# Cross-attention and expert layer: all Wq groups in pieces, bulk loads on ScalarE's queue, another bank for the second turn, a new order of stores and loads ahead of the shared weights

## The diff under test

The third and fourth group of Wq are loaded, cast and subtracted in four pieces each as the first two are, in two units apiece. Wk, Wv, the constants and the first two contexts are loaded by ScalarE, not SyncE. The second tile of x is turned in v_ps, without a wait for the first. xT of the first tile is cast ahead of the first piece of Wq. The last value projections and the cast of the second context come later on ScalarE and VectorE, and the last turn of queries stands ahead of the last quarter of a value projection. SyncE stores the first rows of h ahead of the shared weights, and loads one of those at each of three tiles.

```diff
@@ order on SyncE at the start of the later projection tiles (L430 on) @@
                 if i == 2:
+                    store_h(0)
                     for p in range(2):
                         sp.wait_ge(o_stored[p], 16 * 2 * B)
-                    for n in range(3):
-                        sp.dma_start(shared_raw[n][:].rearrange("p (c n) -> p c n", c=KC),
-                                     shared_w[n].rearrange("(c p) n -> p c n", p=128)).then_inc(shared_loaded[n], 16)
-                    store_h(0)
...
                 store_h(i - 1)
+                if i - 2 < 3:
+                    sp.dma_start(shared_raw[i - 2][:].rearrange("p (c n) -> p c n", c=KC),
+                                 shared_w[i - 2].rearrange("(c p) n -> p c n", p=128)).then_inc(shared_loaded[i - 2], 16)
@@ SyncE at the front @@
+            def load_wq(g):
                 for c in range(KC):
-                    sp.dma_start(stage[1][:, c * 512:(c + 1) * 512], wq[c * 128:(c + 1) * 128, q_cols(1)]).then_inc(second_loaded[c], 16)
+                    if g > 1:
+                        sp.wait_ge(w_lo, KC * (g - 2) + c + 1)
+                    sp.dma_start(stage[g % 2][:, c * 512:(c + 1) * 512], wq[c * 128:(c + 1) * 128, q_cols(g)]).then_inc(piece_loaded[g % 2][c], 16)
...
-            load_second()
+            load_wq(0)
             load_bq(0)
-            sp.wait_ge(w_lo, KC)
+            load_wq(1)
             load_wq(2)
             load_x(2)
             load_x(3)
             load_bq(1)
-            sp.wait_ge(w_lo, 2 * KC)
             load_wq(3)
...
-                if u == 4:
-                    sp.wait_ge(w_lo, 2 * KC + 1)
-                    load_kv(0, wk)
-                if u == 6:
-                    sp.wait_ge(w_lo, 2 * KC + 2)
-                    load_kv(1, wv)
-                if u == 7:
-                    load_ctx(0)
...
-                if u == 24:
-                    sp.wait_ge(ctx_lo, KT)
-                    load_ctx(1)
@@ ScalarE @@
+        def x_bank(i):
+            return v_ps if i == 1 else turn_ps
...
+            def wq_high(g, pieces):
+                for c in pieces:
+                    act.wait_ge(piece_loaded[g % 2][c], 16 * (g // 2 + 1))
+                    nc.scalar.copy(wq_part[0][:, c, q_cols(g)], stage[g % 2][:, c * 512:(c + 1) * 512]).then_inc(w_hi, 1)
+
+            def load_kv(n, w):
+                act.wait_ge(w_lo, KC * (n + 3))
+                act.dma_start(stage[n][:].rearrange("p (c n) -> p c n", c=KC),
+                              w.rearrange("(c p) n -> p c n", p=128)).then_inc(stage_loaded[n], 16)
...
-            first_high(0)
             xT_high(0)
-            for c in range(1, KC):
-                first_high(c)
+            wq_high(0, range(KC))
             xT_high(1)
-            for c in range(KC):
-                second_high(c)
+            wq_high(1, range(KC))
...
-                if u in (1, 3):
-                    wq_high(u // 2 + 2)
+                if 1 <= u <= 4:
+                    wq_high(2 + (u - 1) // 2, range(2 - u % 2 * 2, 4 - u % 2 * 2))
+                if u in (6, 8):
+                    load_kv(u // 2 - 3, (wk, wv)[u // 2 - 3])
+                if u == 9:
+                    load_ctx(0)
+                    load_consts()
+                if u == CTX_AT + KT + 1:
+                    load_ctx(1)
...
-                if u == UNITS:
+                if u == UNITS + 1:
                     v_high(0, 1)
-                    ctx_high(1, 0)
+            ctx_high(1, 0)
@@ VectorE: the same order of pieces (xT_low, wq_low), and at the end of the units @@
-                if u == UNITS:
+                if u == UNITS + 1:
                     v_low(0, 1)
-                    ctx_low(1, 0)
+            ctx_low(1, 0)
@@ TensorE @@
             def turn_x(i):
                 pe.wait_ge(x_normed, i + 1)
-                wait(pe, xT_lo, i)
+                if i > 1:
+                    pe.wait_ge(xT_lo, i)
...
-                    if u in (0, 2):
+                    if u in (0, 2, 4, 6):
                         pe.wait_ge(w_lo, KC * g + c + 1)
-                    elif u in (4, 6) and c == 0:
-                        pe.wait_ge(w_lo, 2 * KC + g - 1)
...
             turn_q(UNITS - 2)
-            project_v(0, 2, range(KC))
+            project_v(0, 2, range(KC - 1))
             turn_q(UNITS - 1)
+            project_v(0, 2, range(KC - 1, KC))
...
                     if s == 0 and h < 2:
-                        pe.wait_ge(qT_lo, UNITS)
+                        pe.wait_ge(qT_lo, UNITS - 1 + h)
```

More of the change, by code:

```diff
@@ L248, in xattn_ffn_kernel @@
         second_loaded = [sem(f"second_loaded{c}") for c in range(KC)]
+        piece_loaded = (wide_loaded, second_loaded)
         q_back = [sem(f"q_back{r}") for r in range(Q_RING)]
@@ L956, in load_x @@
                 sp.dma_start(x_sb[i % 2][:], rows(x_rows, i)).then_inc(x_loaded[i % 2], 16)
-            def load_second():
+            def load_wq(g):
                 for c in range(KC):
-                    sp.dma_start(stage[1][:, c * 512:(c + 1) * 512], wq[c * 128:(c + 1) * 128, q_cols(1)]).then_inc(second_loaded[c], 16)
[L962 to L968, removed]
+                    if g > 1:
+                        sp.wait_ge(w_lo, KC * (g - 2) + c + 1)
+                    sp.dma_start(stage[g % 2][:, c * 512:(c + 1) * 512], wq[c * 128:(c + 1) * 128, q_cols(g)]).then_inc(piece_loaded[g % 2][c], 16)
             def load_bq(half):
@@ L974, in load_ctx @@
             def load_ctx(b):
+                sp.wait_ge(ctx_lo, KT * b)
                 sp.dma_start(ctx_raw[:], ctxT[b]).then_inc(ctx_loaded, 16)
@@ L992, in _ @@
             sp.dma_start(qw_sb[:], qn_col).then_inc(qw_loaded, 16)
-            for c in range(KC):
-                sp.dma_start(stage[0][:, c * 512:(c + 1) * 512], wq[c * 128:(c + 1) * 128, q_cols(0)]).then_inc(wide_loaded[c], 16)
-            load_second()
+            load_wq(0)
             load_bq(0)
-            sp.wait_ge(w_lo, KC)
+            load_wq(1)
             load_wq(2)
@@ L1001, in _ @@
             load_bq(1)
-            sp.wait_ge(w_lo, 2 * KC)
             load_wq(3)
             for u in range(UNITS + 3):
-                if u == 4:
-                    sp.wait_ge(w_lo, 2 * KC + 1)
-                    load_kv(0, wk)
-                if u == 6:
-                    sp.wait_ge(w_lo, 2 * KC + 2)
-                    load_kv(1, wv)
-                if u == 7:
-                    load_ctx(0)
-                    for dst, src in ((bk_sb, bk_rows), (bv_sb, bv_cols), (kw_sb, kn_col)):
-                        sp.dma_start(dst[:], src).then_inc(consts_loaded, 16)
-                    sp.dma_start(mask_sb[:], mask).then_inc(consts_loaded, 16)
                 if u % 8 in (0, 1) and 8 <= u < UNITS - 8:
                     load_x(tile_of(u) + 2)
-                if u == 24:
-                    sp.wait_ge(ctx_lo, KT)
-                    load_ctx(1)
                 if u == 41:
-                    sp.wait_ge(w_lo, 4 * KC + 2)
+                    sp.wait_ge(w_lo, 6 * KC)
                     sp.wait_ge(q_stored[0], 32 * 10)
@@ L1062, in slot @@
                 if g == 1 and b + 2 < B:
-                    sp.wait_ge(ctx_lo, KT * (b + 2))
                     load_ctx(b + 2)
@@ L1142, in xT_high, with load_consts, load_ctx @@
                 wait(act, q_proj, 8 * (i // 2 - 1))
[L1143 to L1155, removed]
+                nc.scalar.copy(xT_part[i // 2 % 2][i % 2][0][:].rearrange("p c n -> p (c n)"), x_bank(i)[:]).then_inc(xT_hi, 1)
+            def wq_high(g, pieces):
[6 more added lines that the diff above has]
+                              w.rearrange("(c p) n -> p c n", p=128)).then_inc(stage_loaded[n], 16)
+            def load_consts():
+                for dst, src in ((bk_sb, bk_rows), (bv_sb, bv_cols), (kw_sb, kn_col), (mask_sb, mask)):
+                    act.dma_start(dst[:], src).then_inc(consts_loaded, 16)
+            def load_ctx(b):
+                wait(act, ctx_lo, KT * b)
+                act.dma_start(ctx_raw[:], ctxT[b]).then_inc(ctx_loaded, 16)
             def kv_high(n, c):
-                act.wait_ge(stage_loaded[n], 32)
+                act.wait_ge(stage_loaded[n], 16)
                 nc.scalar.copy((wk_part, wv_part)[n][0][:, c, :], stage[n][:, c * 512:(c + 1) * 512]).then_inc(w_hi, 1)
@@ L1256, in slot @@
                     h = s - WO_AT
-                    act.wait_ge(wide_loaded[h // 4], 32)
+                    act.wait_ge(wide_loaded[h // 4], 48)
                     nc.scalar.copy(wide_part[0][:, h // 4, h % 4 * H:(h % 4 + 1) * H], wide_raw[:, h // 4, h % 4 * H:(h % 4 + 1) * H]).then_inc(wo_hi, 1)
@@ L1305, in xT_low, with wq_low @@
                 part = xT_part[i // 2 % 2][i % 2]
-                nc.vector.tensor_tensor(part[1][:].rearrange("p c n -> p (c n)"), turn_ps[:],
+                nc.vector.tensor_tensor(part[1][:].rearrange("p c n -> p (c n)"), x_bank(i)[:],
```

(27 more changed lines are left out.)

## What the kernel has to compute

```python
x = x + xattn(layernorm(x), ctx)        # q, k, v = in @ W + b; q and k RMS-normed per head
                                        # softmax(q k^T / sqrt(128) + mask) v, then @ Wo
x = x + ffn(layernorm(x))               # argmax router over 8 experts, silu(xe Wg) * (xe Wu) @ Wd,
                                        # plus a shared expert of the same form
```

## Baseline

| | |
|---|---|
| median of 3 runs | 1394.8 us (1392.34 to 1395.97) |
| profiled execution | 1397.14 us, its span 1395.3 us |
| TensorE busy | 1334.3 us (96%) |
| VectorE, ScalarE, GpSimd busy | 999.9, 818.2, 285.0 us |
| mean granted clock of TensorE | 0.985 |
| chain that ended last | TensorE 75%, issue 11%, GpSimd 5%, VectorE 5% |

### Its profile

How to read it: one execution, slowest core, us unless ns; L and a number is a source line. 1 busy time by engine, 2 the same in 40 slices (tenths; PEclk the granted TensorE clock), 3 DMA queues, 4 the chain that set the end, 5 groups by cost and what they waited for, 6 DMA issues and landing times.

```text
span 1395.3 us, 22066 instructions
## 1 busy us (share of the span) xinstructions
PE 1334.3 (96%) x6791; PEld 1125.0 (81%) x6791; DVE 999.9 (72%) x2556; ACT 818.2 (59%) x2276; POOL 285.0 (20%) x380
## 2 busy tenths in 40 slices
PE   6999998999999999999999999899999997999995
PEld 5777787888888888888888888788877885777774
DVE  6797756888888888888887877344444334999994
ACT  4575554677777667676667665222222113899994
POOL 2443442111111111111111110000001010233332
PEclk9999999999999999999999999999999998999997
DMA  6757634558332323323332353644353236883331
GB/s 217 228 168 213 198 115 135 157 155 221 98 86 77 102 82 102 102 83 94 90 101 72 92 141 96 202 136 128 106 199 127 84 126 218 242 239 85 72 73 30
DMA packets 245422, 184.60 MB, mean 132 GB/s; under 512 B 110919, under 2 KB 207803, under 8 KB 245306
## 3 DMA queue, kind: packets, MB, share of 16 engines
q1 hardware_dynamic: 231994, 155.80, 37.9%
q0 software_dynamic: 5824, 12.97, 4.0%
q10 hardware_dynamic: 7488, 14.43, 3.1%
HBM read 118.65 MB, written 66.35 MB: 133 GB/s over the span
## 4 chain that ended last, share of the span: by engine, by line
PE 75%; issue 11%; POOL 5%; DVE 5%; ACT 2%; DMA 1%; ACTq 0%; POOLq 0%; SPq 0%; DVEq 0%
PE score_ps L296 11%; PE score_ps L298 10%; PE score_ps L297 10%; PE o_ps L296 5%; PE o_ps L298 5%; PE o_ps L297 5%; PE k_ps L296 4%; PE k_ps L298 4%; PE k_ps L297 4%; POOL small L1101 4%; PE pT_ps L1629 4%; PE v_ps L296 2%; PE v_ps L297 2%; PE v_ps L298 2%; PE turn_ps L1629 2%
## 5 line engine op out<-in xcount | busy, mean ns | idle before, releaser
L1243 ACT ACTIVATE probs<-probs,small 112x375 f32<-112x375 f32 x256 | 155.6, 609 | 82.9 <-DVE small L1425 79.7
L1420 DVE CUSTOM_DVE_ANT_0 probs<-score_ps,mask_sb 112x375 f32<-112x375 f32 x256 | 139.9, 547 | 49.5 <-PE score_ps L298 46.4
L422 DVE TENSOR_TENSOR chunk_lo<-expert_sb,chunk_hi 128x512 fp32r<-128x512 f32 x252 | 160.3, 688 | 15.9 <-ACT chunk_hi L417 15.2
L417 ACT CAST chunk_hi<-expert_sb 128x512 fp32r x252 | 146.2, 620 | 28.6 <-PE o_ps L298 10.7
L1107 POOL TENSOR_SCALAR small<-small 125x4 f32<-125x4 f32 x48 | 9.2, 193 | 470.9 <-ACT k_squares L1183 470.7
L1183 ACT ACTIVATE k_squares<-k_sb 125x128 bf16<-125x128 f32 x192 | 57.1, 298 | 75.2 <-DVE k_sb L1359 75.2
L1433 DVE TENSOR_SCALAR probs<-probs,small 112x375 f32<-112x375 f32 x256 | 94.8, 413 | 4.6
L296 PE MATMUL score_ps<-kT_hi,qT_hi 128*112 128x376 f32 x256 | 86.0, 336 | 2.4 <-DVE qo_lo L1352 2.4
L298 PE MATMUL score_ps<-kT_hi,qT_lo 128*112 128x376 f32 x256 | 85.9, 336 | 0.0
L297 PE MATMUL score_ps<-kT_lo,qT_hi 128*112 128x376 f32 x256 | 85.8, 335 | 0.0
L1274 ACT CAST pT_hi<-pT_ps 125x448 fp32r<-125x448 f32 x128 | 61.9, 532 | 33.0 <-PE pT_ps L1629 33.0
(11 more groups left out here) (240 smaller groups left out, 3868.0 us busy)
## 6 DMA issues: line engine op xcount, KB each, us to landing
q_hi<-qo_hi SPq DMA_DIRECT2D x56, 256.0 KB, 2.3
q_lo<-qo_lo SPq DMA_DIRECT2D x56, 256.0 KB, 2.9
qT_hi<-q_hi SPq DMA_DIRECT2D x64, 224.0 KB, 3.5
qT_lo<-q_lo SPq DMA_DIRECT2D x64, 224.0 KB, 3.4
attended<-o_sb SPq DMA_DIRECT2D x64, 224.0 KB, 2.4
at_raw<-attended SPq DMA_DIRECT2D x14, 1024.0 KB, 5.5
ctx_raw<-ctxT SPq DMA_DIRECT2D x16, 750.0 KB, 4.8
xs_rows<-zeros SPq DMA_DIRECT2D x4, 1344.0 KB
```

What stands on the lines that cost most here:

```text
L417: nc.scalar.copy(chunk_part[k % RING][0][:], chunk_of(held, k)).then_inc(chunk_hi, 1)
L422: nc.vector.tensor_tensor(chunk_part[k % RING][1][:], chunk_of(held, k), chunk_part[k % RING][0][:].bitcast(F32), ALU.subtract).then_inc(c ...
L1243: nc.scalar.activation(probs[s % 2][0:S, h, :], probs[s % 2][0:S, h, :], ACT.Exp, bias=neg_top[:, h:h + 1], accum_out=total[:, h:h + 1]).t ...
L1420: nc.vector.tensor_tensor_reduce(probs[s % 2][0:S, h, :], score_ps[h % 2][0:S, 0:SE], mask_sb[:], 1.0, LOWEST, ALU.add, ALU.max, top[:, h: ...
```

## A guess before measuring

The prediction took TensorE, busy 96% of the span, to bound the kernel. Terms of 7.6 us (output projection), 3.7 us (front) and 1 us (before attention) sum to 12.3 us, giving 1382.5 us, range 1377.5 to 1388.

## Timing with the edit

Run time stayed within half a per cent, down by 0.34%.

| | before | after |
|---|---|---|
| median of 6 runs | 1394.7 us (1392.34 to 1396.43) | 1389.95 us (1387.41 to 1391.84) |
| ratio to before | | 0.9966 (95% interval 0.9951 to 0.9981) |
| span of the profiled execution | 1395.3 us | 1390.1 us |

The change makes the kernel 4.8 us faster, where 12.3 us were forecast. The time is above the stated range, which ended at 1388 us. The profiled execution is the slowest of the six after (1391.84 us), and that of the kernel before took 1397.14 us, so the spans differ by 5.2 us and the medians by 4.8. TensorE's busy time has not moved (1334.3 us before). This is the head of the page of the kernel after.

The account below looks back on a forecast made before the run.

Parts of the forecast that it names:

- The store of h: Start of output projection: storing first rows of h before shared weights takes back 5.0 us wait plus 2.6 us half clock, 7.6 us.
- The front: First units: earlier first product gives 1.2 us, subtractions in pieces that let small steps through 2.5 us; sum 3.7 us.
- Before attention: Last query units: gap stays near 2 us, clock still falls, qo_hi still waits for an earlier store; 1 us counted.
- The bulk loads: Bulk loads issued by ScalarE: about 0.5 us for each of a few issues, off the path.
- The prediction's way to a slower time: Query stage: weight pieces with waits delay query stores and row loads, starving TensorE by 10 us; 1400 us; slower 0.02.

## Afterwards

### Why the prediction was wrong

The forecast was 1382.5 us, from four terms: 7.6 us at the output projection, 3.7 us at the front, 1 us before attention, and nothing for the bulk loads that ScalarE was to issue. The first three came out about as large as forecast. The fourth was wrong, and it is the main cause of the missing time: issued two units later than before, the bulk loads delay a query store, TensorE stands still for 5.5 us and then works at half clock, and with these loads issued two units earlier the kernel took 1384.46 us instead of 1389.95.

**The store of h (7.6 us forecast).** The prediction said that TensorE waited 5.0 us for h_out because its buffer's store stood behind three 1 MB loads, and that half clock cost 2.6 us behind it. The trace after has neither the wait nor the half clock, and the kernel before with this part alone took 1388.18 instead of 1395.56 us: 7.4 us. In three traces of kernels with the new order (that one, the changed kernel, and the changed kernel with its bulk loads two units earlier) the stretch from the first to the fourth turned tile of h is 7.62 us shorter. The first store of h had landed 12.1 us after its issue; with the new order no store of h took more than 6.2 us. This term is shown by itself.

**The front (3.7 us forecast).** The forecast was 2.5 us from splitting the 2.29 us subtractions, which let small steps through, and 1.2 us from an earlier first product. TensorE's waits for q_sb from 20 to 40 us went from 4.0 to 1.1 us, while a second wait of 0.46 us for x_sb appeared beside the one that was there. The first product came at 9.89 instead of 10.64 us, 0.75 us and not 1.2. In all the changed kernel leads by 3.7 us at the query cast of unit 2. That this sum is right to a tenth is luck in part: one execution of a kernel whose front was unchanged led by 1.1 us at that unit.

**Before attention (1 us forecast).** The trace of the changed kernel gains 0.8 us between the query cast of unit 53 and the first output of attention, and the cast of the last unit still waits for the store of two units earlier, as was said (the gap is 1.94 us, before 2.35).

```profile
233.47 0.69 ACT L1176 ACTIVATE qo_hi<-score_ps,qws 128x512 fp32r<-128x512 f32 x1 [1.71 <-DMA q_lo<-qo_lo]
...
234.99 0.43 PE L300 MATMUL score_ps<-kT_hi,qT_hi 128*112 128x376 f32 x1 [1.94 <-DVE qo_lo L1334]
```

**The bulk loads: the step that failed.** The prediction said of the loads of Wk, Wv, context and constants: "ScalarE pays about 0.5 us for each of a few bulk issues, off the path." This priced the issuing and put the transfers themselves at nothing. The issues are short indeed (0.36 to 0.44 us for each of the large ones). But they come two units later: Wv at 46.21 instead of 40.64 us, the context at 48.31 instead of 43.47. TensorE, meanwhile, runs 3.6 us ahead of its old schedule and wants its query stores and rows of x sooner; that alone does no harm, as the two kernels with the early loads are still 3.8 and 4.4 us ahead at unit 10. Wv (1 MB), context (0.75 MB), constants (0.4 MB), stores of 0.5 MB a unit and rows of x of 0.25 MB a tile meet. The DMA engines are 0.90 to 1.04 busy from 40 to 55 us, which alone tells little, as they are 0.83 to 1.10 busy there in the kernel before too. But the store of unit 5 needs up to 9.9 us where it had needed up to 6.0 before, and no store there more than 7.9. ScalarE stands for 8.2 us, TensorE for 5.5, and TensorE then works at 1.2 GHz for 3.7 us. The lead of 3.6 us turns into a lag of 1.9, a loss of 5.5 us. (This is not the length of the wait: it took the place of one of 1.23 us, and the half clock comes on top.)

That this is the main cause was tested. With the loads left on ScalarE but issued two units earlier, the kernel took 1384.46 us (ratio 0.9924), 11.1 us under the kernel before and within 1.2 us of the 12.3 that were forecast. With the loads on SyncE at the late units it took 1391.05 us on the same chip, 6.6 us more. With them on SyncE at the early units it took 1384.44. So the place is worth 5.5 to 6.6 us (6.3 if the changed kernel and the one with early loads are each set against the kernel before that ran beside it), and the choice of queue nothing measurable: 0.02 us at the early units, and at the late ones the intervals of the ratios, 0.9969 and 0.9966, nearly coincide, though there Wv went out 3.1 us earlier on SyncE. What TensorE's wait hangs on varies with the order: in the changed kernel a query store, with all loads on SyncE at the late units the rows of x that are issued behind the context (4.34 us). The Trainium skill states in "DMA: Bandwidth & Descriptors", section "Issuing engines are not separate DMA queues", that transfers started by different engines run on the same 16 DMA engines and interleave. The runs agree with it: the same loads at the early units took 1384.46 us from ScalarE and 1384.44 from SyncE.

The prediction's way to a slower time did name delayed query stores and row loads. But it blamed the waits among the weight pieces in the orders of SyncE and ScalarE, and put a loss of 10 us on the query stage as a whole. The delay was real, its origin was the place of the bulk loads (the early-load kernels keep the weight pieces and lose nothing), and it came once.

**Not settled.** Moving only Wk and Wv earlier took 1389.5 us and left a wait of 3.70 us; moving only context and constants later, to unit 14, cut the wait to 1.90 us and still took 1390.99 us; its lead over the kernel before goes to nothing in the units behind the moved load. That bytes in this stretch add up fits both traces, but how much each load is to blame is not shown. The changed kernel's profile also loses 1.7 us behind the output projection. Of this 1.5 us fall where its clock drops to half behind a wait of 2.6 us, and an equal wait of the kernel before is followed by the full clock; why the clock falls in one and not in the other is not shown.

### What to carry to other kernels

A transfer that is moved to an idle queue is still a transfer at another time: before moving an issue, list what else is in flight for the ten microseconds around its new time, and which buffer waits on a store among it. A stage that has been made faster wants its stores and loads sooner. Here bulk loads issued early did no harm, two units later they cost about 6 us, and putting a part of them off by five units more (to unit 14) did not help. When a buffer is reused after a store, put that store ahead of any bulk load in the order of issue: here three 1 MB loads ahead of one 256 KB store cost 7.4 us, the half clock behind the wait included.

### What the runs showed that was not expected

A wait of TensorE can cost twice, and its length does not say by itself whether it will. Behind the 5.0 us wait of the kernel before and the 5.5 us wait of the kernel after, the granted clock was 0.50 for 5.2 and 3.7 us of work. Behind waits of 1.2 and 1.5 us it stayed at 1.00. Before attention a wait of 1.94 us in the kernel after, instead of 2.35, with one of 0.97 us behind it, was still followed by a clock of 0.51 and matmuls 0.42 us apart, against 0.23 at the full clock. But at the front of the kernel before waits of 1.98 and 1.75 us left the clock at 1.00, and of two waits of 2.6 us at the same place in the shared expert one was followed by half clock and the other was not.

Single profiles scatter in the later stages, and the clock accounts for it. The kernel with the store order alone led by 9.07 us at the fourth turned tile and by 12.02 at the first expert output block, though the code between them is that of the kernel before. Behind a wait of 4.0 us for `block_in`, which both have, the kernel before shows a granted clock of 0.64, 0.63, 0.86 and 0.89 in four windows of 7 us (from 1164 to 1192 us), and the one with the new store order 0.52 in one window (1157 to 1164 us) and 1.00 in the four that follow. By these shares the first loses at most 3.5 us more than the second, an estimate, and the lead grew by 2.95 us. A difference of three microseconds in one profile of those stages is no evidence of a change, and the medians above, not the spans, carry the verdicts.
